# A two-layer graph attention kernel: the folded vectors of layer 0 from VectorE, a changed load order and changed instruction orders

## The edit

The transposed `w0T` is neither passed nor loaded. TensorE spreads the layer 0 vectors over all partitions (`spread_a0`), and VectorE multiplies `w0` as it lies with them and sums along the row (`fold_0`, four instructions of 128x256). `w0` is loaded right behind `x0`, ahead of `x1`, and `x1` comes in two halves. The rows of graph 0 are projected without the two extra columns (`wh_tile`), which follow in a product of their own (`wh_columns`). The first layer norm of graph 1 goes from VectorE to ScalarE (`mean_by_act`, `centre_by_act`, `var_by_act`), and graph 1 is turned in halves. The columns of the folds of layers 1 and 2 are turned whole, where before a product with a selection picked them. The warm-up has 9 and 3 products of constants instead of 10 and 6. The orders of all engines are new; three more of the transposed attention matrices (`p1T_out`) go by VectorE, and two more of the `xl2_out` copies.

```diff
-HALVES = (0,)
-TURNS_BY_VECTOR = {(0, 2), (0, 3), (1, 2), (2, 0), (3, 0)}
+HALVES = (0, 1)
+LATE_COLUMNS, CENTRED_BY_ACT = (0,), ((0, 1, 0), (0, 1, 1))
+TURNS_BY_VECTOR = {(0, 1), (0, 2), (0, 3), (1, 1), (1, 2), (3, 0), (3, 2), (3, 3)}
...
@@ sync: loads
-            load_x0(sp, 0)
-            load_x0(sp, 1)
-            load_x(sp, 1)
-            load_wT(sp, 0)
+            load_halves(sp, 0)
             load_w(sp, 0)
+            load_halves(sp, 1)
             load_adj(sp, 0)
...
@@ scalar: new functions, and the start of the order
+            def mean_by_act(g, t):
+                x_there(act, g, t)
+                act.activation(passed[:, CENTRED_BY_ACT.index((0, g, t)), 0, :], x_sb[g][:, t, :], ACT.Copy, scale=-1.0 / D,
+                               accum_out=minus_mean[g][:, t:t + 1]).then_inc(minus_mean_ready, 1)
+            def centre_by_act(g, t):
+                act.wait_ge(minus_mean_ready, 1 + CENTRED_BY_ACT.index((0, g, t)))
+                act.activation(h[0][g % 2][:, t, :], x_sb[g][:, t, :], ACT.Identity, bias=minus_mean[g][:, t:t + 1]).then_inc(centred[g], 1)
+            def var_by_act(g, t):
+                act.wait_ge(centred[g], t + 1)
+                act.activation(passed[:, CENTRED_BY_ACT.index((0, g, t)), 1, :], h[0][g % 2][:, t, :], ACT.Square, scale=D ** -0.5,
+                               accum_out=mv[0][g][:, t, 1:2]).then_inc(var_ready, 1)
...
             hT_half_out(act, 0, 0, 0)
             hT_half_out(act, 0, 1, 2)
+            mean_by_act(1, 0)
+            mean_by_act(1, 1)
+            centre_by_act(1, 0)
+            centre_by_act(1, 1)
+            var_by_act(1, 0)
+            hT_half_out(act, 1, 0, 5)
+            var_by_act(1, 1)
+            hT_half_out(act, 1, 1, 6)
             prelu_0(0, 0, 7)
             prelu_0(0, 1, 7)
             exp_0(0, 0)
+            hT_out(act, 0, 2, 1)
             exp_0(0, 1)
...
@@ vector: fold_0 is new; the start of the order
+            def fold_0(c, k, b):
+                if c == 0 and k == 0:
+                    dve.wait_ge(w_in[0], 16)
+                    dve.wait_ge(a0_ps, 1)
+                dve.tensor_tensor_reduce(products[c][:, k, :], w[0][:, c, 0:D], bank[b][:, k * D:(k + 1) * D], 1.0, 0.0, ALU.mult, ALU.add,
+                                         w[0][:, c, D + k:D + k + 1]).then_inc(w0a_ready, 1)
...
             stats_of(0, 0, 0)
             mean_of(0, 0, 0)
+            stats_of(0, 0, 1)
             centre(0, 0, 0)
-            stats_of(0, 0, 1)
             mean_of(0, 0, 1)
-            stats_of(0, 1, 0)
-            stats_of(0, 1, 1)
-            mean_of(0, 1, 0)
-            mean_of(0, 1, 1)
             centre(0, 0, 1)
-            centre(0, 1, 0)
-            centre(0, 1, 1)
-            wa_out(0, 1)
+            fold_0(0, 0, 1)
+            fold_0(0, 1, 1)
+            fold_0(1, 0, 1)
+            fold_0(1, 1, 1)
             far_of(dve, 0)
-            hT_out(dve, 0, 1, 3)
+            cols_0(0, 3, 4)
             stats_of(0, 2, 0)
             stats_of(0, 2, 1)
-            cols_0(0, 4, 5)
...
@@ vector: the end of the order
-            result(3, 1, 1, columns=RIGHT)
             result(3, 1, 3, columns=LOWER, product=9)
+            result(3, 1, 6, columns=RIGHT)
...
@@ tensor
+            def spread_a0(b, *before):
+                pe.wait_ge(const_ready, 1)
+                pe.wait_ge(vec_in, 16)
+                free(before)
+                for k in range(2):
+                    for c in range(KC):
+                        last = turn(bank[b][:, k * D + c * P:k * D + (c + 1) * P], a0_c[:, c, k:k + 1].to_broadcast([P, P]))
+                last.then_inc(a0_ps, 1)
...
@@ fold_columns
-                    last = pe.matmul(bank[b][:, n * c:n * (c + 1)], folded[i][:, c * P:(c + 1) * P], pick, start=True, stop=True)
+                    last = turn(bank[b][:, c * P:(c + 1) * P], folded[i][:, c * P:(c + 1) * P])
...
@@ wh_tile
+                if g in LATE_COLUMNS:
+                    project(bank[b][:, 0:D], 0, g, t, slice(0, D))
+                else:
+                    project(bank[b][:, 0:D + 2], 0, g, t, slice(0, D + 2)).then_inc(wh_ps, 1)
+
+            def wh_columns(g, t, b):
+                pe.wait_ge(w0a_ready, 2 * KC)
+                project(bank[b][:, D:D + 2], 0, g, t, slice(D, D + 2)).then_inc(late_ps, 1)
...
-            keep_busy(7, 10)
+            keep_busy(7, 9)
             turn_half(0, 0, 0)
-            keep_busy(7, 6)
-            fold_0(0, 1)
-            fold_0(1, 1)
+            keep_busy(7, 3)
+            spread_a0(1)
             turn_half(0, 1, 2)
-            turn_h(0, 1, 3)
-            wh_tile(0, 0, 4)
-            wh_tile(0, 1, 5)
-            wh_tile(1, 0, 6)
+            wh_tile(0, 0, 3)
+            wh_tile(0, 1, 4)
+            wh_columns(0, 0, 3)
+            wh_columns(0, 1, 4)
+            turn_half(1, 0, 5)
+            turn_half(1, 1, 6)
             spread_0(0, 7)
...
```

More of the change, by code:

```diff
@@ L67, in gat_kernel @@
         folded = [None, sb("folded1", [P, KC * P]), sb("folded2", [P, H * P // KC])]
-        sums = sb("sums", [P, H // KC, 2])
+        products = [sb(f"products{c}", [P, 2, D]) for c in range(KC)]
         b2_bc = sb("b2_bc", [P, D])
@@ L160, in p1T_ready, with by_vector, x_there, wh_done @@
             return (p1T_by_dve if by_dve else p1T_by_act), before
+        def by_vector(n, g, t):
+            return sum((n, i, j) not in CENTRED_BY_ACT for i in range(G) for j in range(T) if (i, j) <= (g, t))
+        def x_there(eng, g, t):
+            eng.wait_ge(*((x_first[g], 16) if g in HALVES and t == 0 else (x_in[g], 16)))
+        def wh_done(eng, g):
+            if g in LATE_COLUMNS:
+                eng.wait_ge(late_ps, T * (1 + LATE_COLUMNS.index(g)))
+            else:
+                eng.wait_ge(wh_ps, T * sum(i not in LATE_COLUMNS for i in range(g + 1)))
         def w_columns(i):
@@ L184, in hT_out @@
                 if n == 0:
-                    eng.wait_ge(wh_ps, count(g - 2, T))
+                    wh_done(eng, g - 2)
                 else:
@@ L271, in add_b2, with load_halves @@
                               ALU.add).then_inc(x1b_ready, 1)
-        def load_x0(eng, t):
-            eng.dma_start(x_sb[0][:, t:t + 1, :], x[0][:, t:t + 1, :]).then_inc((x_first, x_in[0])[t], 16)
+        def load_halves(eng, g):
+            for t in range(T):
+                eng.dma_start(x_sb[g][:, t:t + 1, :], x[g][:, t:t + 1, :]).then_inc((x_first, x_in)[t][g], 16)
         def load_x(eng, g):
@@ L359, in more_constants @@
                     pool.memset(rows[:, :, 2 + D:], 1.0).then_inc(fixed_ready, 1)
[L361 to L364, removed]
             def rstd_of(n, g):
-                hold(pool, mv_ready[n], count(g, T), held_pool)
+                if n == 0 and (0, g, 0) in CENTRED_BY_ACT:
+                    pool.wait_ge(var_ready, T)
+                hold(pool, mv_ready[n], max(1, by_vector(n, g, T - 1)), held_pool)
                 pool.tensor_scalar(veps[n][g][:], mv[n][g][:, :, 1], EPS, None, ALU.add).then_inc(veps_ready[n], 1)
@@ L457, in _ @@
             hp_out(0, 1)
[L458 to L462, removed]
+            folded_out(act, 1, 3)
+            hT_out(act, 0, 3, 5)
+            hp_out(1, 4)
+            prelu_0(2, 0, 1)
+            prelu_0(2, 1, 1)
+            hT_out(act, 1, 0, 3)
             exp_0(2, 0)
-            hp_out(1, 1)
             exp_0(2, 1)
-            hT_out(act, 1, 0, 0)
-            wh_out(act, 2, 0, 7)
-            wh_out(act, 2, 1, 4)
-            hT_out(act, 1, 1, 0)
[L470 to L480, removed]
+            wh_out(act, 2, 0, 6)
+            wh_out(act, 2, 1, 7)
+            prelu_0(3, 0, 0)
+            prelu_0(3, 1, 0)
+            folded_out(act, 2, 3)
+            exp_0(3, 0)
+            hp_out(2, 7)
+            exp_0(3, 1)
+            hT_out(act, 1, 1, 0)
+            xl1b_out(act, 0, 0, 6)
+            xl1b_out(act, 0, 1, 6)
+            wh_out(act, 3, 0, 2)
+            wh_out(act, 3, 1, 5)
             prelu_1(0, 0, 0)
@@ L545, in _ @@
             prelu_1(2, 3, 1)
-            prelu_2(0, 0, 7)
-            elu_exp(1, 3, 2)
+            elu_exp(1, 3, 5)
+            prelu_2(0, 1, 6)
+            p1T_out(act, 2, 1, 2)
             exp_1(2, 3, 0)
+            elu_exp(2, 0, 7)
+            exp_1(2, 3, 1)
             prelu_1(3, 0, 0)
[L550 to L554, removed]
+            elu_exp(2, 1, 6)
+            exp_2(0, 0, 2)
@@ L555, in _ @@
             prelu_1(3, 0, 1)
             prelu_1(3, 1, 0)
+            p1T_out(act, 2, 2, 0)
+            prelu_1(3, 1, 1)
+            prelu_1(3, 2, 0)
             exp_1(3, 0, 0)
+            xl2_out(act, 1, 0, 1)
+            prelu_1(3, 2, 1)
             exp_1(3, 0, 1)
[L559 to L562, removed]
+            p1T_out(act, 2, 3, 2)
+            elu_exp(2, 2, 0)
             exp_1(3, 1, 0)
+            exp_1(3, 1, 1)
@@ L564, in _ @@
+            prelu_1(3, 3, 0)
+            prelu_2(1, 0, 1)
             exp_2(0, 1, 6)
```

(229 more changed lines are left out.)

425 lines of the change are left out of this document (158 added, 267 removed).

## The program it belongs to

```python
# x: (32, 256, 256), adj: (32, 256, 256), about 0.8% of the entries are 1
def layer0(h, W, a, adj):                       # one head
    Wh = h @ W
    s_i, s_j = Wh @ a[:256, 0], Wh @ a[256:, 0]
    e = leaky(s_i[:, :, None] + s_j[:, None, :])            # leaky: slope 0.2
    e = where(adj > 0, e, -9e15)
    return leaky(einsum('bij,bjf->bif', softmax(e, axis=1), Wh))

def gat_layer(x, mask, W, a_src, a_dst, bias, concat):      # 4 heads of 128, then 1 of 256
    xl = (x @ W).reshape(B, N, H, F)
    e = leaky(einsum(xl, a_src)[:, :, None] + einsum(xl, a_dst)[:, None])
    e = where(mask, e, -1e9)
    out = einsum('bsdh,bshf->bdhf', softmax(e, axis=1), xl)
    return (concat ? heads side by side : mean over heads) + bias

h = maximum(layernorm(x), 0);  x = x + layer0(h, W0, a0, adj)
h = maximum(layernorm(x), 0)
h = elu(gat_layer(h, adj or self, W1, ..., concat=True))
x = x + gat_layer(h, adj or self, W2, ..., concat=False)
```

## The kernel as it stood

| | before |
|---|---|
| median of 3 runs | 97.98 us (97.88 to 98.99) |
| profiled execution, its own time | 97.28 us |
| its span, slowest core | 95.6 us (cores 94.0 to 95.6) |
| PE (TensorE matmul) busy | 87.7 us, 92% |
| DVE (VectorE) busy | 76.2 us, 80% |
| ACT (ScalarE) busy | 68.7 us, 72% |
| POOL (GpSimd) busy | 15.5 us, 16% |

### Profiler output for the unedited kernel

The page is one execution under the profiler, slowest core; times in us unless marked ns, Lnnn a source line. Parts: engine busy times, 40 slices in busy tenths (PEclk is TensorE's granted clock), DMA queues, the critical chain, the costliest instruction groups (busy, mean ns, idle before and its releaser), DMA issues. The chain is left out here.

```text
span 95.6 us, 1901 instructions; the slowest of 8 cores (94.0 to 95.6 us)
## 1 busy us (share of the span) xinstructions
PE 87.7 (92%) x472; PEld 71.0 (74%) x472; DVE 76.2 (80%) x312; ACT 68.7 (72%) x197; POOL 15.5 (16%) x31
## 2 busy tenths in 40 slices
PE   6979388999999999989999999999999999997870
PEld 2439174898788778868887888888988888886560
DVE  0553389889949879989999999999999996593770
ACT  4011038779378899999999999999899995706310
POOL 5033074965620040040000000000000000000000
PEclk9999999999999999999999999999999999999999
DMA  1989899910003501600440000800001011001033
GB/s 42 138 245 240 301 372 364 307 69 7 0 0 27 194 5 21 199 3 9 58 161 0 0 0 2 202 24 0 7 0 55 0 55 55 0 7 58 0 110 110
DMA packets 5178, 8.23 MB, mean 86 GB/s; under 512 B 656, under 2 KB 3120, under 8 KB 5168
## 3 DMA queue, kind: packets, MB, share of 16 engines
q1 hardware_dynamic: 5024, 8.11, 29.5%
q10 hardware_dynamic: 144, 0.00, 0.1%
HBM read 7.05 MB, written 1.06 MB: 85 GB/s over the span
## 5 line engine op out<-in xcount | busy, mean ns | idle before, releaser
L1026 PE MATMUL bank<-w_sb,hT 128*128 128x258 f32 (+2 forms) x96 | 23.4, 387 | 1.8 <-DVE hT L154 1.8
L1026 PEld LDWEIGHTS bank<-w_sb,hT 128*128 128x128 f32 x96 | 17.6, 190 | 5.2 <-DVE hT L154 2.2
L420 ACT ACTIVATE y<-y,shift 128x256 f32<-128x256 f32 x32 | 16.2, 509 | 0.0
L1085 PE MATMUL bank<-p1T,xl 128*128 128x256 f32 x64 | 16.0, 380 | 0.0
L1096 PE MATMUL bank<-w_sb,h2T 128*128 128x258 f32 x64 | 15.7, 383 | 0.0
L414 ACT ACTIVATE y<-src,cols 128x256 f32<-128x256 f32 x32 | 15.1, 509 | 0.3 <-DMA src<-columns 0.3
L665 DVE CUSTOM_DVE_ANT_0 y<-y,far 128x256 f32<-128x256 f32 x32 | 13.0, 413 | 0.9 <-ACT y L414 0.7
L959 PE MATMUL bank<-ident,y 128*128 128x128 f32 x80 | 12.6, 276 | 1.3 <-DVE y L261 1.0
L1096 PEld LDWEIGHTS bank<-w_sb,h2T 128*128 128x128 f32 x64 | 11.7, 190 | 1.7 <-issue 0.3
L959 PEld LDWEIGHTS bank<-ident,y 128*128 128x128 f32 x80 | 9.5, 141 | 4.5 <-DVE y L261 1.9
L1085 PEld LDWEIGHTS bank<-p1T,xl 128*128 128x128 f32 x64 | 11.4, 191 | 1.3
(11 more groups left out here) (70 smaller groups left out, 132.2 us busy)
## 6 DMA issues: line engine op xcount, KB each, us to landing
src<-columns SPq DMA_DIRECT2D x4, 512.0 KB, 4.4
adj_sb<-inputs SPq DMA_DIRECT2D x4, 256.0 KB, 8.8
w_sb<-inputs SPq DMA_DIRECT2D x2, 512.0 KB, 10.6
out<-x_sb SPq DMA_DIRECT2D x7, 128.0 KB, 1.7
x_sb<-inputs SPq DMA_DIRECT2D x3, 256.0 KB, 7.9
w1T_raw<-inputs SPq DMA_DIRECT2D x1, 512.0 KB, 8.8
w2T_raw<-inputs SPq DMA_DIRECT2D x1, 512.0 KB, 10.9
x_sb<-inputs SPq DMA_DIRECT2D x2, 128.0 KB, 2.4
```

What stands on the lines that cost most here:

```text
L420: act.activation(y[:, t, :], y[:, t, :], ACT.Exp, bias=shift1[g][:, hd, t:t + 1], scale=-1.0, accum_out=den1[g][:, hd, t:t + 1]).then_inc( ...
L1026: last = pe.matmul(dst, hT[n][g % 2][:, c, t * P:(t + 1) * P], w[n][:, c, columns], start=(c == 0), stop=(c == KC - 1))
L1085: last = pe.matmul(bank[b][:, 0:NN], xl1[g % XL1_SLOTS][:, st, hd, :], pT[:, st * NN:(st + 1) * NN], start=(st == 0), stop=(st == T - 1))
```

## A guess before measuring

The prediction took the ramp as what the change shortens, before a middle where all three engines are nearly always busy: -1.8 + 0.2 + 0.6 + 0.1 = -0.9 us, from 97.98 to about 97.0 us, range 95.3 to 98.7.

## Measured

Slower: a run takes 1.3% more time than it did.

The changed kernel takes 99.10 us (median of 5 runs, 97.92 to 99.25), where the kernel before takes 97.98 us (97.66 to 100.18 in the 5 runs of the same comparison). The ratio is 1.0133, with a 95% interval of 1.0075 to 1.0191: slower by 1.3%. The forecast was 97.0 us in a range of 95.3 to 98.7.

The account below looks back on a forecast made before the run.

Parts of the forecast that it names:

- 0.2 us for small products: On PE: some ten small products are added and as many lost, about 0.2 us more.
- 0.1 us at the end: At the end: the right half of the last tile now waits behind the left one, 0.1 us more.
- more VectorE copies in a full middle cost 0.6 us: Middle, 95% full of VectorE work: three more transposed matrices and two xl2 copies, about 2.4 us, take back 0.6 us through waits.
- The rival named for the slower side: VectorE limits the middle, its added 2.4 us count fully, the ramp wins only about 1.0 us: 99.7 us; no own chance given.
- without a cost in the middle it would be 96.4 us: Case where the new order of the middle costs nothing: 96.4 us or a little less.
- the dense stretch starts 1.8 us sooner: Ramp: mask about 1.0 us sooner without w0T, logit columns near 10.6 instead of 12.74 us, most of PE's wait gone: -1.8 us.
- ScalarE's layer norm of graph 1: Ramp: the layer norm moved to ScalarE lies where ScalarE works only 0.38 of 4 us.
- VectorE's four products for the fold: Ramp: four fold instructions, about 4 x 0.41 = 1.7 us, fall into VectorE's idle 3.15 us ahead of adj0.

## Looking back

### Why the prediction was wrong

The prediction was 97.0 us (95.3 to 98.7) against 97.98 before. The measured 99.10 us lies above its range, and on the other side of the time before. Its sum was an earlier start worth 1.8 us, less 0.2 us for small products, 0.6 us for waits in the middle and 0.1 us at the end.

**The main cause: a pair of copies was split over two engines that count up one semaphore.** In the kernel before both copies of layer 2's projected rows of a graph were made by the same engine. The change gives one to ScalarE and one to VectorE, and TensorE, which needs one emptied bank, waits for the count of both. On the slowest core it waited 0.72 us near 57 us for a bank that had been empty since 55.6 us, and 0.89 us near 80 us for one empty since 78.2 us, and the other cores show the same two waits (0.7 and 0.9 us). In the mean of the cores PE's idle time from 24 to 84 us rose from 0.36 to 2.18 us, and 1.6 us of that are these two waits. With a semaphore for each copy, and nothing else altered, it fell to 0.19 us and the kernel's ratio to the one before from 1.0133 to 1.0001. With both copies of a pair on one engine again it was 0.9996. So the whole measured loss of 1.3% is this wait, as far as these two ratios tell, which are good to 0.5% either way.

**The step "more VectorE copies in a full middle cost 0.6 us" had the wrong mechanism and was mis-sized.** It priced the extra copies as load. The load did no harm: with all of it still on VectorE but a semaphore for each copy, TensorE was hardly idle (0.19 us from 24 to 84 us). As the timeline has it, the extra work stood in VectorE's order in front of the copy that the common count waited for: two transposed matrices, 1.29 us, ahead of the copy at 80.13 us. The two waits cost 1.6 us of TensorE's time, nearly three times the term. The prediction named the two more copies that go to VectorE, but not that each was half of a pair with one count. The rival named for the slower side, VectorE as the limit of the middle, gave a time near the measured one (99.7 us) for the wrong reason; that nearness is luck. And where the prediction says that without a cost in the middle it would be 96.4 us, its own terms give 96.5 us.

**The step "the dense stretch starts 1.8 us sooner" was read from one core.** The rows were those of the slowest core, whose mask of graph 0 had waited 3.15 us for its load (`adj0`) and whose TensorE had then waited 1.8 us for VectorE's copy. In the same execution the other cores waited 0.2 to 1.9 us for it, and only one more of them had TensorE wait for the copy, 0.7 us. In the mean of the cores the first masked tile came at 12.89 us before and 11.67 us after, 1.2 us sooner, and TensorE's idle time in the first 24 us fell from 2.30 to 1.45 us. At the columns of graph 0 that layer 1 starts from, 0.66 us of it was left. Four kernels with the new start and three with the old were profiled once each: over them the first masked tile comes at 11.8 against 12.9 us, and the columns again 0.66 us sooner. The term was mis-sized by nearly three times.

**That lead did not reach the metric, and the sum took for granted that it would.** With a semaphore for each copy, the kernel with the new start has the ratio 1.0001 (0.9951 to 1.0050) and the same kernel with the old start (`w0T` loaded, the fold on TensorE, graph 1's layer norm on VectorE) 0.9966 (0.9909 to 1.0023); with the common count it is 1.0133 against 1.0146. The metric is the slowest of 8 cores. In the timed runs that were compared, with a semaphore for each copy, the mean of the cores' spans was 93.6 us with the new start, against 94.5 us of the kernel before, 0.9 us shorter; with the old start it was 94.5 against 94.8 us, 0.3 us shorter. So the new start gave the mean of the cores 0.6 us. The slowest core was no shorter either way, 95.7 against 95.6 us and 96.0 against 95.8 us.

The cores had moved apart: the fastest and the slowest lay 3.6 us apart with the new start and 2.9 us with the old one, against 1.9 and 1.8 us in the kernel before. So most of the widening is there without the new start; the new start alone, on the old orders, widens it as well, to 3.6 us. A part of it may be the clock: in four of the seven compared runs with the new start the slowest core had a granted clock of 0.98, in the kernel before in one of nine. Over the cores with at least 0.99 alone, the slowest is at 95.1 against 95.4 us, 0.3 us shorter, and the spread is 3.0 us with the new start and 2.8 us with the old one, against 1.7 and 1.8 us. What moves the cores apart is open.

Put alone onto the kernel before, with its orders, the new start made it slower, 1.0163 (1.0043 to 1.0282). There the lead was gone when layer 1's first activation started (32.84 us against 32.72). Ahead of that activation the columns make a trip through memory: SyncE writes 4 KB, waits until they have landed, and reads them back. ScalarE waited 1.2 us in the mean of the cores for that trip, where in the kernel before it had waited 0.1 us: the trip was nearly on the path already, just hidden behind ScalarE's own work. In the changed kernel this wait was 0.6 us in the mean and 0.99 us on the slowest core. The trip does not explain the spread of the cores: with the new orders, the old start and a semaphore for each copy the write and the wait for it took 1.23 to 1.34 us on every core, as in the kernel before, and the cores lay 2.9 us apart all the same.

**What held, and what held in part.** ScalarE's layer norm of graph 1 did fall into idle time: in the mean of the cores ScalarE's busy time from 8 to 12 us rose from 0.43 to 3.34 us, and PE's, which it feeds, from 3.70 to 3.94 of 4 us. VectorE's four products for the fold (0.42 us each) did not hold up the mask: on the slowest core they ran from 7.13 to 8.5 us and the mask followed at 8.51 us, where the kernel before had it at 8.7 us at the soonest. But they did not fill the 3.15 us of idle time that the prediction put them into, which was that one core's; six of the 8 cores had waited only 0.2 to 1.3 us there. They took the time of the layer norm that went to ScalarE, and VectorE's busy time from 8 to 12 us went only from 2.67 to 2.86 us in the mean. The small terms, 0.2 us for small products and 0.1 us at the end, were not tested one by one.

### What to carry to other kernels

When copies are shared out over engines for balance, look at who counts them: a semaphore that two engines count up can't say which of two buffers is free, so each waiter waits for the slower of the two copies. Give every buffer a signal of its own or keep its pair on one engine; here that alone was worth 1.3 to 1.8%. And before a wait at the start is booked as a gain, read it on all cores, and follow it to the next trip through memory and to the slowest core, which is what is timed.

### What the runs showed of the hardware that was not expected

The cores of one execution differ by more than the 0.9 us that was sought. In the profiled execution of the kernel before the first masked tile starts at 12.45 to 14.25 us, though all 8 cores run the same program on inputs of the same size. A 4 KB write to memory, on which the next transfer waits, took 1.24 to 1.34 us in the kernel before on each core, and 1.89 to 2.14 us on each core when the new start alone was put onto that kernel; no run here tells why. And a nearly full row for VectorE is no sign that it is the limit: in the changed kernel with a semaphore for each copy it was busy for 57.6 to 58.4 us of the 60 us from 24 to 84 us, more than in the kernel before (53.8 to 54.9), while the kernel took the same time.
